# A graph-attention layer and a gated attention block on one core: row maxima ahead of copies, values and sums in four groups a head, means folded into the subtraction

## What was changed

VectorE's turn of the first phase does the score steps 2 and 3 and the negation ahead of both its copies. In the second phase `values` 1 and 2 stand together behind slot 4, `values` 3 with `sums` 3 and 2 behind slot 6; `sums` 0 (slot 8) and `values` 0 (slot 10) stay. The mean's multiplication by 1/D goes into the subtraction.

```diff
@@ first phase, VectorE, body
                     score(s, 0)
                     score(s, 1)
-                if g.real():
-                    turn_copy(g, 2)
                 if r.real():
                     dve.wait_ge(S["yexp"], r.num + 1)
...
                     score(s, 2)
-                if g.real():
-                    turn_copy(g, 3)
-                if s.real():
                     score(s, 3)
                     negate(s)
+                if g.real():
+                    turn_copy(g, 2)
+                    turn_copy(g, 3)
@@ second phase, VectorE
             def mean(x, sm, x_sem, x_count, chain_sem, tb):
-                ch = Chain(dve, chain_sem, 2, tb.num)
                 dve.wait_ge(x_sem, x_count)
-                ch.step(nc.vector.tensor_reduce(sm[:], x, AX.X, ALU.add))
-                ch.settle()
-                ch.step(nc.vector.tensor_scalar(sm[:], sm[:], 1.0 / D, None, ALU.mult))
-                ch.end()
+                nc.vector.tensor_reduce(sm[:], x, AX.X, ALU.add).then_inc(chain_sem, 1)
             def centre(x, sm, out, chain_sem, out_sem, tb):
-                dve.wait_ge(chain_sem, (tb.num + 1) * 2)
-                nc.vector.tensor_tensor(out, x, bcast(sm[:], 2, D), ALU.subtract).then_inc(out_sem, 1)
+                dve.wait_ge(chain_sem, tb.num + 1)
+                nc.vector.scalar_tensor_tensor(out=out, in0=bcast(sm[:], 2, D), scalar=-1.0 / D, in1=x,
+                                               op0=ALU.mult, op1=ALU.add).then_inc(out_sem, 1)
@@ second phase, TensorE, between
                 if ending.real():
-                    if u in (2, 4, 6):
-                        values(ending, u // 2)
-                    if u in (6, 7, 8):
-                        sums(ending, (3, 2, 0)[u - 6])
+                    if u == 4:
+                        values(ending, 1)
+                        values(ending, 2)
+                    if u == 6:
+                        values(ending, 3)
+                        sums(ending, 3)
+                        sums(ending, 2)
+                    if u == 8:
+                        sums(ending, 0)
```

## The program it belongs to

```python
def _L0_gnn_ref(x, adj, W, a):
    h = jnp.einsum('bnf,fo->bno', x, W)
    e = e_src[:, :, None] + e_dst[:, None, :]
    e = jnp.where(e > 0, e, ALPHA * e)
    e = jnp.where(adj > 0, e, NEG_INF)
    attention = jax.nn.softmax(e, axis=-1)
    return jax.nn.elu(jnp.einsum('bnm,bmo->bno', attention, h))
...
def _L0_ffn_ref(x, ...):
    ...
    scores = jnp.einsum('bnesd,bntd->bnest', q, k) * d ** 0.5 + causal
    att = jax.nn.softmax(scores, axis=-1)
    qkv = jnp.einsum('bnest,bntd->bnesd', att, v)
    ...
    hn = layernorm(mixed + resid, ln_g, ln_b)
    ...
    hx = layernorm(hx + fx, fnorm_g, fnorm_b)
...
x = x + _L0_gnn_ref(_layernorm(x, axis=-1), adj, L0_gnn_W, L0_gnn_a)
x = x + _L0_ffn_ref(_layernorm(x, axis=-1), ...)
```

## The kernel as it stood

| what | us |
|---|---|
| median of 3 runs (1326.97 to 1336.63) | 1329.55 |
| profiled execution, its own time | 1333.65 |
| span of its trace | 1331.9 |
| TensorE matmul busy | 1161.6 (87%) |
| VectorE busy | 967.2 (73%) |
| ScalarE busy | 644.1 (48%) |
| GpSimd busy | 686.5 (52%) |
| ScalarE idle ahead of the exponents of the first phase, waiting for neg_max | 42.0 |
| mean granted TensorE clock, share of full | 0.931 |

### Profiler output for the unedited kernel

The page is one execution under the profiler, slowest core; times in us unless marked ns, Lnnn a source line. Parts: engine busy times, 40 slices in busy tenths (PEclk is TensorE's granted clock), DMA queues, the critical chain, the costliest instruction groups (busy, mean ns, idle before and its releaser), DMA issues.

```text
span 1331.9 us, 22282 instructions
## 1 busy us (share of the span) xinstructions
PE 1161.6 (87%) x7590; PEld 604.0 (45%) x7590; DVE 967.2 (73%) x2605; ACT 644.1 (48%) x1249; POOL 686.5 (52%) x615
## 2 busy tenths in 40 slices
PE   3877886369899999999999999999999999999952
PEld 2544443134444454545454544445454545454421
DVE  4777774156587878788887878787878787878642
ACT  2778775024454545454544445454545454545411
POOL 3466664112264654656555556464655645565553
PEclk9999998569899999999999999899989998999965
DMA  5333210484636365555647364636455655544000
GB/s 146 114 119 120 83 68 0 79 117 67 90 57 88 66 95 86 86 85 85 89 77 101 63 91 65 89 66 89 75 79 85 87 85 81 84 72 65 10 9 8
DMA packets 76833, 103.94 MB, mean 78 GB/s; under 512 B 8496, under 2 KB 35536, under 8 KB 76720
## 3 DMA queue, kind: packets, MB, share of 16 engines
q1 hardware_dynamic: 76720, 102.51, 46.2%
HBM read 21.36 MB, written 4.19 MB: 19 GB/s over the span
## 4 chain that ended last, share of the span: by engine, by line
PE 53%; DMA 11%; DVE 8%; issue 4%; ACT 2%; POOL 2%; SPq 2%; ACTq 0%; POOLq 0%; DVEq 0%
PE b_p L1163 12%; PE b_out L1200 9%; PE b_sum L1213 8%; PE b_p L1180 8%; DMA QS<-q 5%; DMA QS<-mrow 4%; PE b_tail L1297 3%; PE b_p L1183 3%; PE b_tail L1151 3%; PE b_p L1168 2%; DVE b_p L876 1%; DVE fx L962 1%; DVE minus_max L890 1%; PE b_tail L1271 1%; PE b_tail L1274 1%
## 5 line engine op out<-in xcount | busy, mean ns | idle before, releaser
L826 POOL TENSOR_TENSOR s_prob<-s_prob,s_prob_j 128x512 f32<-128x512 f32 x192 | 254.8, 1349 | 267.2 <-PE b_out L1200 262.1
L876 DVE CUSTOM_DVE_ANT_0 b_p<-b_p,causal 128x512 f32<-128x512 f32 (+1 forms) x512 | 317.2, 633 | 101.8 <-PE b_p L1163 99.1
L1163 PE MATMUL b_p<-KS,QS 96*128 96x512 f32 (+3 forms) x1024 | 339.7, 389 | 14.9 <-DVE s_row_max L876 8.0
L1141 ACT ACTIVATE s_prob_j<-b_p 128x512 f32<-128x512 f32 x384 | 223.3, 596 | 189.4 <-PE b_p L1180 135.6
L1180 PE MATMUL b_p<-QS,KS 98*128 98x512 f32 x640 | 286.0, 448 | 13.2 <-DMA QS<-mrow 12.3
L1163 PEld LDWEIGHTS b_p<-KS,QS 96*128 96x128 f32 x1024 | 177.1, 196 | 243.1 <-DVE s_row_max L876 100.6
L1141 ACT ACTIVATE s_prob<-b_p 128x512 f32<-128x512 f32 x256 | 152.7, 596 | 249.2 <-PE b_p L1180 174.2
L881 DVE TENSOR_REDUCE s_row_max<-b_p 128x2 f32<-128x512 f32 (+1 forms) x192 | 132.4, 690 | 69.4 <-PE b_p L1168 68.8
L1180 PEld LDWEIGHTS b_p<-QS,KS 98*128 98x128 f32 x640 | 127.4, 199 | 29.9 <-issue 16.6
L1200 PE MATMUL b_out<-s_prob_j,V 128*32 128x384 f32 (+2 forms) x1536 | 125.2, 399 | 4.0 <-ACT s_prob_j L1141 3.9
L812 POOL TENSOR_TENSOR rstd_b<-var_b,neg_half 128x16 f32<-128x16 f32 x16 | 46.6, 2910 | 117.0 <-DVE var_b L968 117.0
(11 more groups left out here) (159 smaller groups left out, 1863.8 us busy)
## 6 DMA issues: line engine op xcount, KB each, us to landing
QS<-q SPq DMA_DIRECT2D x192, 256.0 KB, 6.0
adj<-in_adj SPq DMA_DIRECT2D x16, 1024.0 KB, 5.4
KS<-s SPq DMA_DIRECT2D x48, 256.0 KB, 5.6
live<-live SPq DMA_DIRECT2D x64, 128.0 KB, 9.4
x_all<-in_x SPq DMA_DIRECT2D x16, 256.0 KB, 5.7
sxT<-sxT_all SPq DMA_DIRECT2D x16, 256.0 KB, 5.8
out<-fo SPq DMA_DIRECT2D x16, 256.0 KB, 5.8
QS<-mrow SPq DMA_DIRECT2D x64, 16.0 KB
```

Of the source, the lines that this page charges most:

```text
L826: nc.gpsimd.tensor_tensor(to, to, prob_j[:, v - T], ALU.add).then_inc(S["added"], 1)
L876: nc.vector.tensor_tensor_reduce(out=src, in0=src, in1=k["causal"][:, N - width:N], scale=1.0, scalar=-3e38, op0=ALU.add, op1=ALU.max, acc ...
L1141: nc.scalar.activation(prob(h, v).rearrange("p e q -> p (e q)"), b_p2[:, v % 2], ACT.Exp, scale=SCALE).then_inc(S["p2_exp"], 1)
L1163: ins = nc.tensor.matmul(bank[:, i], QS[0:KROWS, h.n, e, P * tile:P * tile + P], KS[0:KROWS, h.bt.par, h.n, 0:width], start=(i == 0), stop ...
```

## A guess before measuring

The prediction took VectorE and ScalarE waiting for each other to set the first phase and TensorE to bound the second. It summed 1329.5 - 30 - 11 = 1288 us, range 1266 to 1309.

## Measured

Faster: a run takes 3.5% less time than it did.

The changed kernel takes 1283.47 us (median of 6 runs, 1275.97 to 1289.38) against 1328.47 us for the kernel before on the same chip: ratio 0.9654, 95% interval 0.9618 to 0.9690. The profiled execution took 1276.94 us, its span 1275.2 us, so the two traces differ by 57 us where the medians differ by 45.

What follows compares the result with a forecast made beforehand.

Steps and rivals of the forecast that it cites:

- The first phase: First phase, VectorE's new order: a batch falls from 12.3 to 10.1 us, about 2.2 us over some 14 batches, 30 us.
- Two groups fewer in each head: Second phase, TensorE: each group of 32-column matmuls costs nearly 0.2 us; two fewer in 64 heads gain up to 25 us.
- The waits for VectorE in the bare slots: Second phase, slots 0 to 3 lose their filler, so TensorE waits for VectorE's row maxima; 11 us of gain left.
- The strongest counter-case: Second phase: bare slots make TensorE wait 0.8 us more a head (51 us), eating both gains: 1335 us; slower got 0.03.
- The means folded away: The means folded into the subtraction are off the path: gain nothing.
- a second: Second phase: the gain left from two groups fewer a head after TensorE's waits for VectorE, 11 us.

Runs made afterwards that it cites:

- the four groups: Only the second phase's values and sums regrouped on TensorE, against the kernel before: 1303.79 us, ratio 0.9830.

## Review

### Why the total was right and its two terms were not

The main cause of the 45 us is two separate gains: some 20 us in the first phase from the order of VectorE (1308.1 us with that alone, 1329.3 before; 19 us by the ratio of the runs) and some 24 us in the second from the regrouping (1303.8 us with that alone; 23 by the ratio). The second one comes from the third head of each batch: 18.33 us before, 16.09 with the regrouping alone, 0.2 us less in the three other heads together. In the trace of the whole change the 16 third heads are 35.8 us shorter, all others together 0.7. Before, TensorE stalled in that head, and in 12 of the 16 batches its clock fell to half there.

**1. The first phase: 30 us were forecast, some 20 measured.** Right was where the time goes: ScalarE's wait for the negated maxima fell from 42.0 us to 12.3, and VectorE's wait of 1.96 us at the copies is gone. The step that failed is the length of a turn: VectorE without its gaps would need 9.5 us a batch, and 10.1 were taken. It took durations along from the old place. At the new place, two operations run into GpSimd's: the combination of y and x takes 1.53 us in place of 0.68 and the 128x4 negation 0.85 in place of 0.17. So VectorE is busy for 10.55 us of a turn, 9.33 before, and a turn measures 11.20 us, 12.32 before. The Trainium skill, page "SBUF — State Buffer", section "Who interferes with whom", says that a VectorE instruction with two SBUF inputs, or in a 2-port mode, and a GpSimd instruction that reads SBUF shut each other out for a whole instruction. The trace agrees: the negation (125.08 to 125.93) ends with the GpSimd multiplication beside it (124.87 to 125.91), and the copies out of PSUM, beside a GpSimd addition, keep their 0.6 us each. How the 1.1 us by which the turn is longer than forecast divides between the two is open: with the negation moved to ScalarE a turn took 11.0 us, since VectorE then waited longer elsewhere.

**2. Two groups fewer in each head: up to 25 us were forecast, and about that was found.** The price of nearly 0.2 us for each group of 32-column matmuls held. With the products moved behind late slots but not merged, the kernel took 1325.5 us and a batch 61.7 us; with the four groups it took 1303.8 us and a batch 60.0: 1.7 us less for eight groups fewer, 0.2 each, and 22 us in all. The Trainium skill, page "TensorEngine Tiling (Array Packing)", section "Key Properties", says that a change of the tiling mode drains the engine. The trace agrees in that the steps into and out of a block are 0.1 us longer (0.32 and 0.34 us in place of 0.23); that a drain is what fills them is not shown.

**3. The waits for VectorE in the bare slots: right in kind, too small.** The first slots of a head lose the work that filled them, so TensorE would wait for VectorE's row maxima; 14 us were set against the 25. The new waits measure 19.2 us in 12 batches, so about 26 us in 16: they take back the whole of point 2. They are not in every head, as was reckoned, but at two places of a batch: 1.0 us ahead of slot 4 of the first head, and 0.6 us in slot 2 of the fourth, where the tail waits for another operation of VectorE. The strongest counter-case, 0.8 us in each head and 51 us in all, is twice what came. With the products moved and not merged, the waits came and the merging's gain did not: 1325.5 us, ratio 0.998.

**4. What the sum left out is the third head.** The step that failed is that the second phase was taken as bound by TensorE at one pace, so that only groups and bare slots counted. The profile before already showed the exceptions: a wait for the transfer of the row of maxima (12.3 us in all) and a granted clock of 0.86 and 0.93 in some stretches. In the third head of a batch the queue holds six transfers of 256 KB, four of 128 KB for the live masks, and behind them the row of maxima (16 KB) that TensorE needs at slot 6. The issues, before:

```profile
587.88 1.85 SPq L749 DMA_DIRECT2D KS<-s  x3
589.82 1.87 SPq L756 DMA_DIRECT2D QS<-q  x3
593.54 2.48 SPq L763 DMA_DIRECT2D live<-live  x4
599.37 0.65 SPq L743 DMA_DIRECT2D QS<-mrow  x1
```

and after:

```profile
555.70 1.85 SPq L747 DMA_DIRECT2D KS<-s  x3
557.65 1.87 SPq L754 DMA_DIRECT2D QS<-q  x3
562.14 2.48 SPq L761 DMA_DIRECT2D live<-live  x4
567.52 0.65 SPq L741 DMA_DIRECT2D QS<-mrow  x1
```

From the first key load to the matmul that waited for the row, 17.8 us pass before (it starts at 605.72) and 17.3 after (572.98). That time is set by the transfers: from 589 to 604 us before, the DMA engines are busy in every stage of 1 us (share 0.97 or more), most of them at about 130 GB/s. TensorE came 1.08 us too early in that batch before, and 0.31 us in the one after. The key loads wait for the last unit of scores in slot 4, which now comes ahead of the products and not behind them, so they start sooner (3.4 us behind the second head's transposition of maxima, 4.3 before). The block behind slot 4 covers the making of fxT, the transposed copy that the tail needs in slot 5 (waits of 6.5 us before and 1.2 after, in 440 to 1180 us). What each of these two is worth by itself was not tried. With shorter stalls came fewer falls of the clock, 3 stretches of half clock in place of 12. In the trace before, third heads without a fall took 16.6 to 17.3 us, those with 3.4 us at half clock 17.8 to 18.8, those with 6.8 us 19.5 to 20.2. The last batch, which loads no next keys, took 14.5.

That this is the lever is shown by a swap of two issues in the kernel before, the row of maxima ahead of the live masks, with everything else left as it was: the third head falls to 15.9 us, one stretch of half clock is left, and the kernel falls to 1293.4 us, ratio 0.975.

**5. The means folded away: nothing was forecast, nothing gained.** Alone they took 1330.6 us, ratio 1.003. Two operations of 0.17 us a batch are not on the path.

That the forecast of 1288 us came so near the 1283.5 us is luck: a first term that was some 10 us too large (30 us) stood beside a second that was some 13 us too small (11 us), because it lacked the largest gain.

### What to carry to other kernels

Don't take an operation's duration along when it moves: look what runs beside its new place on an engine that can block it, as GpSimd did VectorE here. In an engine that looks full, search for the few places where it stops and its clock falls behind the stop; they can hold more than all the small costs of its steady stream, and a small urgent transfer belongs ahead of large patient ones in a queue. Moving work away from where it filled a gap brings the gap's wait back elsewhere, so count both.

### What the hardware showed beyond expectation

A VectorE operation on 128x4 elements took 0.85 us in place of 0.17 next to a GpSimd operation, and one on 128x512 took 1.53 in place of 0.68, in each of 12 turns in a row (1.52 to 1.53).

Before the change, between 290 and 1200 us, TensorE's clock fell to half only in the third heads, around waits of up to 1.0 us for fxT and, in steady batches, up to 1.1 us for a transfer. A single wait of 1.0 us for VectorE's row maxima, which each batch has after the change, was followed by a fall in one of 12 cases between 440 and 1180 us (granted clock 0.70 and then 0.50 in the stages of 1 us from 901 us):

```profile
900.88 0.44 PE L1158 MATMUL b_p<-KS,QS 96*128 96x384 f32 x1 [1.03 <-DVE s_row_max L874]
```

With the products moved and not merged, two of the three stretches of half clock began at such a wait (691 and 1125 us). Why these and not the others is open.
